# Weight loads of GpSimd two at a time and released by converted chunks, tiles on multiples of 128 bytes, step words read a step ahead, two turned tiles

## Chip, cores and metric

The kernel runs on one core of one Trainium2 chip. The metric is the device time of one execution in microseconds (us), lower is better. The kernel before took 732.25 us (median of 3 runs, 728.93 to 732.43). The times that the profile's rows show come from one further execution, of 731.6 us.

## The reference

`x` is 32 samples of 128 tokens by 512, `cond_8` is 32 rows of 8 numbers. All is float32.

```python
def _L0_cond_ref(x, w, W_base, b_base, As, Bs):          # 8 rank-16 updates, SCALING = 2
    out = jnp.einsum('btc,oc->bto', x, W_base) + b_base
    h = jnp.einsum('btc,erc->bter', x, As)
    lora = jnp.einsum('bter,eor,be->bto', h, Bs, w)
    return out + lora * SCALING

def _L1_cond_ref(x, opcode_onehot, W_up, b_up, W_gate, b_gate, W_down, b_down):
    expert = jnp.argmax(opcode_onehot, axis=-1)           # one of 8 experts for each sample
    wu, bu = (W_up[expert], b_up[expert])                 # and so for gate and down
    up = jnp.einsum('bsd,bhd->bsh', x, wu) + bu[:, None, :]
    gate = jnp.einsum('bsd,bhd->bsh', x, wg) + bg[:, None, :]
    hidden = jax.nn.silu(up) * gate                       # h = 1024
    return jnp.einsum('bsh,bdh->bsd', hidden, wd) + bd[:, None, :]

x = x + _L0_cond_ref(x, cond_8, ...)
x = x + _L1_cond_ref(x, cond_8, ...)
```

## The kernel before, in words

**First stage (0 to 140 us).** Eight groups of four samples go through the base product and the low-rank product. The result x1 goes to a scratch tensor in memory, once as it is and once turned. Meanwhile VectorE sorts the samples by expert and writes a table: the order of the samples (T_SAMPLE), a word for each step (T_WORD), the expert of each run (T_EXPERT), the number of runs and the first sample of each (T_START). A run is a row of samples with the same expert. With these inputs there are 8 runs; they start at the samples 0, 5, 9, 15, 21, 23, 25 and 30 of the sorted order.

**Second stage (from 140 us).** One step for each sample, 0 to 31, in that order. In step s TensorE makes four quarters for sample s (up and gate, each in two halves, 12 matmuls a quarter) and then the down product for sample s - 2 (24 matmuls). Every product is three matmuls, of a value split into a high and a low part: high by high, high by low, low by high (lines 909 to 911). So a step is 72 matmuls of 128x128 by 128x512, in the type float32r, 4 bytes an element. The stationary operand is the sample (x_split, hid_split); the moving operand is the weights w_hi and w_lo.

The weights of a run are 12 chunks of 128x1024: chunks 0 to 4 are "early", 5 to 7 "mid" (these eight are up and gate), 8 to 11 "down". A chunk is loaded into raw (0 to 5) or raw_late (6 to 11). ScalarE copies it to w_hi (line 516), VectorE subtracts to w_lo (line 692). w_hi and w_lo exist once, so a chunk is split between the last product that reads the old one and the first that reads the new one. When sample s + 1 starts a run, chunks 0 to 4 are split in step s; when sample s starts one, chunks 5 to 7 in step s; when sample s - 2 starts one, chunks 8 to 11 in step s. Steps 7, 11, 17, 23, 25 and 27 and the last product but one so split down chunks; steps 23 and 25 split mid and down chunks. The semaphores early_ready, mid_ready and down_ready count, for every sample, the chunks that are in w_lo (VectorE adds to them where nothing changes too); TensorE waits on them in weights_low.

**GpSimd** loads the chunks of the runs 1 to 7 and the bias rows, in the order of its own queue (lines 373 to 390): for each run r the bias and chunks 0 to 7 of run r + 1, then chunks 8 to 11 and the down bias of run r. A chunk's load waits for raw_early_free, raw_mid_free or raw_down_free, which VectorE raises in free_raw (line 708) behind a whole group of splits; the two parts of a run wait for hid_loaded (lines 378 and 385), the count of loads of hidden that have landed. SyncE's queue has the other transfers of a step: the result of s - 3, hidden of s - 1, x1 of s + 2, the residual of s - 1, and the store of hidden of s.

**Hidden's way.** VectorE multiplies (gated, line 794), turns in blocks of 32 (turn_hidden, line 801) into hid_turned, SyncE stores that to hid_scratch in memory and loads it into hid_t with the blocks exchanged; ScalarE and VectorE split it (hidden_high line 484, hidden_low line 808). The down product is added to a bank that VectorE has seeded with residual and down bias (seed_down, line 782).

**VectorE's order in a step**: split mid, seed_down, hidden_low, gated 0, turn 0, split down and chunks 0, 1, x1_low (line 716), gated 1, turn 1, split 2 to 4. ScalarE has a like order. Both read the word of step s, and that of s - 2, from the table at the start of step s (line 209).

**Where tiles lie.** `place` puts one tile behind the other in each partition and rounds each size up. The first byte is 16,512: w_hi and w_lo 49,152 bytes each, raw 24,576, bias 20,480, lora_w 128, base_b 16 (rounded to 32), table 324 (352), one 32, x1_0 2,048, and then l0_hi, l0_lo, xg, x_hi, x_lo and low; `over` lays x_split, hid_split, hidden and hid_turned on tiles of the first stage, at multiples of 2,048 bytes from their starts.

## Time and profile before

| | |
|---|---|
| Times (3 runs) | 732.25 us median, 728.93 to 732.43 |
| Profiled execution | 731.6 us, of it 729.9 span from the first to the last instruction |
| Mean granted TensorE clock | 0.974 |
| TensorE matmuls | 690.7 us busy (95%), 2891 |
| VectorE | 366.8 us (50%) |
| ScalarE | 302.0 us (41%) |
| GpSimd | 54.0 us (7%) |
| DMA | 146.50 MB, mean 201 GB/s |
| Chunk loads of GpSimd | 84 of 512 KB, median 11.0 us to landing for raw and 6.9 for raw_late |

A matmul's busy time overlaps the next one's, so TensorE's 95% says little of its pace: the starts of two matmuls, one behind the other, tell it. What is lost shows as gaps between the starts. VectorE and ScalarE are half idle, and count only where TensorE waits for one of them.

### The profile page before, as it was taken

What the parts mean: (1) busy time and instruction counts of PE and PEld (TensorE: products, weight loads), DVE (VectorE), ACT (ScalarE), POOL (GpSimd) and SP (SyncE); (2) the same over time, 40 slices, a digit from 0 to 9 for tenths busy, and PEclk for the clock granted to TensorE, in tenths of its full rate; (3) what the DMA queues carried; (4) which work ended last, traced back from release to release, by engine and by line L of the source; (5) the groups of instructions that cost most, each with busy time, mean ns of one, the idle gap of its engine ahead of it and who ended that gap; (6) DMA issues with size and microseconds to landing.
All of it is one profiled execution on the core that took longest, in us unless ns stands there. A gap on an engine that the chain in (4) does not pass through costs nothing.

```text
span 729.9 us, 11484 instructions
## 1 busy us (share of the span) xinstructions
PE 690.7 (95%) x2891; PEld 552.1 (76%) x2891; DVE 366.8 (50%) x499; ACT 302.0 (41%) x432; POOL 54.0 (7%) x109
## 2 busy tenths in 40 slices
PE   8999999999999979997999997999997989799987
PEld 5777888877888858885888885888886868588875
DVE  5867777524355156515335515326466662435523
ACT  5123224133364246434336424337383743435423
POOL 0000000010002100210000210000212120100010
PEclk9999999999999989998999999999998999899999
DMA  7198897688335953595333594332696969633263
GB/s 260 59 274 268 281 310 226 177 289 261 117 104 172 354 180 111 159 353 178 129 101 107 173 356 178 105 117 99 212 378 213 330 225 336 217 118 112 87 216 87
DMA packets 78276, 146.50 MB, mean 201 GB/s; under 512 B 7089, under 2 KB 42930, under 8 KB 76338
## 3 DMA queue, kind: packets, MB, share of 16 engines
q1 hardware_dynamic: 59040, 82.86, 36.4%
q0 software_dynamic: 13888, 54.53, 21.2%
q10 hardware_dynamic: 5330, 8.93, 3.7%
q14 instruction: 15, 0.12, 0.1%
q8 instruction: 3, 0.05, 0.0%
HBM read 104.35 MB, written 41.94 MB: 200 GB/s over the span
## 4 chain that ended last, share of the span: by engine, by line
PE 57%; DMA 23%; DVE 9%; issue 5%; SPq 2%; ACT 1%; DVEq 1%; POOLq 0%; POOL 0%; ACTq 0%
PE bank L909 19%; PE bank L911 19%; PE bank L910 19%; DMA late<-hid_scratch 10%; DMA bias<-l_b 7%; DMA hid_scratch<-late 4%; DVE hid_split L808 2%; DVE w_lo L692 1%; SPq L286 1%; DMA raw<-l_w 1%; DMA l_raw<-l_w 1%; DVE hidden L794 1%; DVE xg L752 1%; ACT hid_split L484 1%; DMA early<-x_scratch 1%
## 5 line engine op out<-in xcount | busy, mean ns | idle before, releaser
L909 PE MATMUL bank<-w_hi,hid_split 128*128 128x512 f32 x248 | 105.0, 424 | 29.9 <-DVE w_lo L692 29.9
L468 ACT ACTIVATE bank<-bias 128x512 f32 (+1 forms) x128 | 76.4, 598 | 130.6 <-DVE hidden L794 114.0
L909 PE MATMUL bank<-w_hi,x_split_even 128*128 128x512 f32 x264 | 104.5, 396 | 2.0 <-DVE x_split_even L692 2.0
L911 PE MATMUL bank<-w_hi,x_split_odd 128*128 128x512 f32 x264 | 104.4, 396 | 0.0
L910 PE MATMUL bank<-w_lo,x_split_even 128*128 128x512 f32 x264 | 104.4, 396 | 0.0
L910 PE MATMUL bank<-w_lo,hid_split 128*128 128x512 f32 x248 | 103.4, 417 | 0.0
L911 PE MATMUL bank<-w_hi,hid_split 128*128 128x512 f32 x248 | 103.0, 415 | 0.0
L909 PE MATMUL bank<-w_hi,x_split_odd 128*128 128x512 f32 x256 | 101.4, 396 | 0.3 <-DVE x_split_odd L692 0.3
L911 PE MATMUL bank<-w_hi,x_split_even 128*128 128x512 f32 x256 | 101.2, 396 | 0.0
L910 PE MATMUL bank<-w_lo,x_split_odd 128*128 128x512 f32 x256 | 101.2, 396 | 0.0
L794 DVE TENSOR_TENSOR hidden<-bank,early 128x512 f32<-128x512 f32 x64 | 44.1, 689 | 103.9 <-PE bank L911 103.8
L782 DVE TENSOR_TENSOR bank<-row,bias 128x512 f32<-128x512 f32 x32 | 22.4, 700 | 137.0 <-DMA bias<-l_b 75.2
L909 PEld LDWEIGHTS bank<-w_hi,hid_split 128*128 128x128 f32 x248 | 50.2, 202 | 45.0 <-DVE w_lo L692 28.6
L692 DVE TENSOR_TENSOR w_lo<-raw,w_hi 128x1024 fp32r<-128x1024 f32 x54 | 63.9, 1216 | 35.0 <-ACT w_hi L516 22.4
L484 ACT ACTIVATE hid_split<-late 128x1024 fp32r<-128x1024 f32 x31 | 32.9, 1061 | 112.3 <-PE bank L911 93.6
L909 PE MATMUL bank<-x_hi,l_hi 128*128 128x512 f32 x160 | 62.6, 391 | 0.5 <-DVE x_lo L692 0.5
L911 PE MATMUL bank<-x_hi,l_lo 128*128 128x512 f32 x160 | 62.2, 389 | 0.0
L910 PE MATMUL bank<-x_lo,l_hi 128*128 128x512 f32 x160 | 62.2, 389 | 0.0
L498 ACT ACTIVATE early<-bank 128x512 f32<-128x512 f32 x64 | 37.9, 592 | 57.2 <-PE bank L911 57.2
L909 PEld LDWEIGHTS bank<-w_hi,x_split_even 128*128 128x128 f32 x264 | 49.6, 188 | 14.4 <-issue 2.4
L911 PEld LDWEIGHTS bank<-w_hi,hid_split 128*128 128x128 f32 x248 | 50.0, 202 | 12.6
L910 PEld LDWEIGHTS bank<-w_lo,hid_split 128*128 128x128 f32 x248 | 50.3, 203 | 12.0
(99 smaller groups left out, 862.1 us busy)
## 6 DMA issues: line engine op xcount, KB each, us to landing
raw<-l_w POOLq DMA_DIRECT2D x42, 512.0 KB, 11.0
raw_late<-l_w POOLq DMA_DIRECT2D x42, 512.0 KB, 6.9
hid_scratch<-late SPq DMA_DIRECT2D x32, 512.0 KB, 3.5
late<-hid_scratch SPq DMA_DIRECT2D x124, 128.0 KB, 3.1
nat_scratch<-turned SPq DMA_DIRECT2D x32, 256.0 KB, 4.8
bias<-l_b POOLq DMA_DIRECT2D x8, 1024.0 KB, 7.9
row<-nat_scratch SPq DMA_DIRECT2D x32, 256.0 KB, 3.0
out<-row SPq DMA_DIRECT2D x32, 256.0 KB, 2.1
```

The source lines that it names most:

```text
L286: sp.dma_start(into[j * QUAD:(j + 1) * QUAD, :].rearrange("b (i m) -> b i m", i=NQ), quads[j]).then_inc(hid_loaded, 16)
L468: nc.scalar.activation(q_ps[q][:, :], bias[:, bass.ds((run % 2) * BIAS + q * N, N)], ACT.Copy).then_inc(q_seeded, 1)
L484: nc.scalar.activation(hid_hi[:, :].rearrange("p (k i a) -> p i k a", k=KH, i=NQ), hid_t[:, :].rearrange("p (i k a) -> p i k a", k=KH, i=N ...
L498: nc.scalar.activation(act_up[:, :], q_ps[2 * half][:, :], ACT.Silu).then_inc(silu_ready, 1)
L692: return nc.vector.tensor_tensor(lo, whole, hi.bitcast(F32), ALU.subtract)
L752: nc.vector.scalar_tensor_tensor(xk(xg[n], m), base_ps[m][:, :].rearrange("p (s t) -> p s t", s=GS), base_b[:, m:m + 1], xk(xg[n], m), ALU ...
L782: nc.vector.tensor_tensor(d_ps[n][:, :].rearrange("t (k i a) -> t k i a", k=KD, i=NQ), resid[:, :].rearrange("t (i k a) -> t k i a", k=KD, ...
L794: nc.vector.tensor_tensor(hidden[half][:, :], q_ps[2 * half + 1][:, :], act_up[:, :], ALU.mult).then_inc(h_ready, 1)
L808: nc.vector.tensor_tensor(hid_lo[:, :].rearrange(by_quad, k=KH, i=NQ), hid_t[:, :].rearrange("p (i k a) -> p i k a", k=KH, i=NQ), hid_hi[: ...
L909: nc.tensor.matmul(dst, still_hi, moving_hi, start=first and not onto, stop=False, skip_group_check=onto)
L910: nc.tensor.matmul(dst, still_hi, moving_lo, start=False, stop=False, skip_group_check=onto)
L911: return nc.tensor.matmul(dst, still_lo, moving_hi, start=False, stop=last, skip_group_check=onto)
```

## The change

Five things are changed.

- GpSimd's chunk loads no longer wait for the free counts that VectorE raised behind a group of splits (free_raw and the three semaphores are gone) but for the counts of w_lo themselves. From the third chunk of each part on, a load also waits until the chunk before the last has landed (wait_landed), and behind chunk 7 GpSimd waits until 6 and 7 have landed. The waits on hid_loaded are gone: the bias and chunk 0 of run r + 1 follow the seeds of the sample before run r, and chunks 8 to 11 of run r follow what is ahead of them in the queue.
- `place` rounds sizes and the first byte up to 128 in place of 32. The first byte is 16,512 in both kernels, and the tiles from w_hi to bias lie where they lay. Those behind lora_w move to multiples of 128.
- The word of a step also holds the run of two samples before (times 256), so one read is enough; ScalarE and VectorE read the word of step s + 1 in the middle of step s, into one of two registers.
- Two hid_turned tiles, with a store semaphore each, for even and odd samples. To make room there is one hidden tile in place of two, and cond and sort_rows share its place.
- In the last products VectorE waits for its own earlier count of down_ready before it adds to it.

```diff
-        at = [(nc.sbuf_base + 31) // 32 * 32]
+        at = [(nc.sbuf_base + ALIGN - 1) // ALIGN * ALIGN]
...
-                at[0] += (4 * cols + 31) // 32 * 32
+                at[0] += (4 * cols + ALIGN - 1) // ALIGN * ALIGN
...
         x1_0 = place("x1_0", D)
+        hidden_at = at[0]
+        hidden = place("hidden", N)
...
-        hid_turned, hid_t = over(xg_at + 4 * GS * D, "late_", [H, H])
+        hid_turned_0, hid_t = over(xg_at + 4 * GS * D, "late_", [H, H])
         x1_split_1, = over(xs_at, "x1_split_odd", [2 * D], F32R)
-        hidden = over(xs_at + 4 * 2 * D, "hidden", [N, N])
+        hid_turned_1, = over(xs_at + 4 * 2 * D, "late_odd", [H])
+        hid_turned = [hid_turned_0, hid_turned_1]
...
-                sp.dma_start(hid_dram[n], hid_turned[:, :]).then_inc(hid_stored, 16)
+                sp.dma_start(hid_dram[n], hid_turned[n][:, :]).then_inc(hid_stored[n], 16)
...
-            def wait_converted(c, runs_done):
-
-                free, size, index = group_of(c, raw_early_free, raw_mid_free, raw_down_free)
-                pool.wait_ge(free, runs_done * size + (index + 1))
+            def wait_converted(c, first_sample):
+
+                ready, size, index = group_of(c, early_ready, mid_ready, down_ready)
+                pool.wait_ge(ready, first_sample * size + (index + 1))
+
+            def wait_landed(c, run):
+
+                pool.wait_ge(raw_loaded[c], run * 16)
...
-                pool.wait_ge(raw_early_free, EARLY)
                 pool.wait_ge(x1_loaded[1], 16)
...
                 for c in range(EARLY):
+                    wait_converted(c, 0)
+                    if c >= 2:
+                        wait_landed(c - 2, 1)
                     load_chunk(expert, c)
                 load_bias(expert, BIAS)
-                pool.wait_ge(raw_mid_free, MID)
-                pool.wait_ge(hid_loaded, 16 * NQ)
+                pool.wait_ge(base_done, G * KD)
                 for c in range(EARLY, UG):
+                    wait_converted(c, 0)
+                    wait_landed(c - 2, 1)
                     load_chunk(expert, c)
+                wait_landed(UG - 2, 1)
+                wait_landed(UG - 1, 1)
...
-                        pool.wait_ge(hid_loaded, start * 16 * NQ)
+                        pool.wait_ge(q_seeded, start * 4)
                         pool.wait_ge(bias_loaded, r * 16 + 16)
                         load_bias(expert, ((r + 1) % 2) * BIAS)
                         for c in range(UG):
-                            wait_converted(c, r)
+                            wait_converted(c, start)
+                            if c >= 2:
+                                wait_landed(c - 2, r + 1)
                             load_chunk(expert, c)
+                        wait_landed(UG - 2, r + 1)
+                        wait_landed(UG - 1, r + 1)
                     expert = entry(pool, T_EXPERT, r, E - 1)
-                    pool.wait_ge(hid_loaded, start * 16 * NQ + 16 * NQ)
+                    start_before = pool.value_load(table[0:1, bass.ds(r + (T_START - 1), 1)], min_val=0, max_val=B)
                     for c in range(UG, CHUNKS):
-                        wait_converted(c, r - 1)
+                        wait_converted(c, start_before)
+                        if c >= UG + 2:
+                            wait_landed(c - 2, r)
                         load_chunk(expert, c)
...
-                word = entry(act, T_WORD, s, 255)
-                before = act.snap(entry(act, T_WORD, s - 2, 255) // 8) if start is None or start >= 3 else None
+                word = act.snap(words[n], min_val=0, max_val=WORD_MAX)
...
                 if not last:
+                    load_word(s + 1, 1 - n)
                     act.wait_ge(bias_loaded, next_run * 16 + 16)
...
-            def free_raw(c, samples_done):
-
-                ready, size, index = group_of(c, early_ready, mid_ready, down_ready)
-                dve.wait_ge(ready, samples_done * size + (index + 1))
-                dve.sem_inc(group_of(c, raw_early_free, raw_mid_free, raw_down_free)[0], 1)
...
-                if not first:
-                    dve.wait_ge(hid_turn_done, s * 2 + (half - 1))
-                nc.vector.tensor_tensor(hidden[half][:, :], q_ps[2 * half + 1][:, :], act_up[:, :], ALU.mult).then_inc(h_ready, 1)
-
-            def turn_hidden(s, half):
+                if half or not first:
+                    dve.wait_ge(hid_turn_done, s * 2 + half)
+                nc.vector.tensor_tensor(hidden[:, :], q_ps[2 * half + 1][:, :], act_up[:, :], ALU.mult).then_inc(h_ready, 1)
+
+            def turn_hidden(s, n, half, first=False):
 
                 dve.wait_ge(h_ready, s * 2 + (half + 1))
-                if half == 0:
-                    dve.wait_ge(hid_stored, s * 16)
+                if half == 0 and not first:
+                    dve.wait_ge(hid_stored[n], (s - n) * 8)
```

GpSimd's queue where it passes from chunk 7 of run r + 1 to chunk 8 of run r, before (ISA rows are register work and waits, l_w is the weights in memory, table the table of runs):

```order
L334 ISA [waits raw_mid_free]
L334 DMA raw_late<-l_w 128x1024
L376 UNCONDITIONAL_BRANCH
L209 ISA
L209 TENSOR_LOAD table
L209 ISA x2
L385 ISA
L349 ISA [waits hid_loaded]
L334 ISA [waits raw_down_free]
L334 DMA raw_late<-l_w 128x1024
```

The same place now:

```order
L339 ISA [waits raw_loaded5,mid_ready]
L339 DMA raw_late<-l_w 128x1024
L390 UNCONDITIONAL_BRANCH [waits raw_loaded7,raw_loaded6]
L214 ISA
L214 TENSOR_LOAD table
L214 ISA x2
L403 ISA
L403 TENSOR_LOAD table
L403 ISA x2
L354 ISA
L339 ISA [waits down_ready]
L339 DMA raw_late<-l_w 128x1024
```

In place of the wait on hid_loaded stand the landings of chunks 6 and 7, and each load has a count of w_lo and the landing of a chunk before it.

VectorE's queue behind the split of down chunks, up to x1_low, before (the last of the four down chunks, then the branch for chunks 0 and 1):

```order
L692 TENSOR_TENSOR w_lo<-raw_late,w_hi 128x1024 [waits hi_down_ready]
L711 ISA
L711 REGISTER_ALU [waits down_ready] x3
L837 UNCONDITIONAL_BRANCH [waits down_ready]
L839 UNCONDITIONAL_BRANCH
L842 ISA
L842 COMPARE_AND_BRANCH
```

The same place now:

```order
L720 TENSOR_TENSOR w_lo<-raw_late,w_hi 128x1024 [waits hi_down_ready]
L860 UNCONDITIONAL_BRANCH
L862 UNCONDITIONAL_BRANCH
L865 ISA
L865 COMPARE_AND_BRANCH
```

The four waits of free_raw behind a group are gone.

## Rows read from the trace of the kernel before

**Rows 1.** Windows of the second stage: from:to, us, busy (instructions), clock, DMA, GB/s

```profile
core 0: us, PE busy (x) PEld busy (x) DVE busy (x) ACT busy (x) POOL busy (x), PEclk, DMA share, GB/s
140.47:726.50 586.03, 553.84 (x2305) 442.38 (x2303) 267.43 (x313) 257.20 (x366) 51.81 (x98) 0.97 0.59 194
232.87:249.67 16.80, 16.80 (x73) 13.53 (x72) 5.31 (x7) 5.70 (x9) 2.64 (x5) 1.00 1.01 338
249.67:273.43 23.76, 19.16 (x73) 15.04 (x72) 9.65 (x11) 9.74 (x13) 2.65 (x5) 0.86 0.63 221
579.59:601.77 22.18, 18.62 (x74) 14.65 (x73) 13.15 (x14) 12.21 (x16) 6.35 (x12) 0.92 0.68 226
703.94:726.50 22.56, 18.57 (x73) 14.38 (x71) 9.70 (x10) 6.98 (x8) 0.02 (x1) 0.92 0.48 160
152.10:165.57 13.47, 11.47 (x48) 8.95 (x49) 3.46 (x6) 4.16 (x7) 2.60 (x5) 1.00 0.96 349
```

**Rows 2.** Waits of TensorE and VectorE: in total us, times, longest

```profile
PE bank L909 <- DVE w_lo L692: 29.9, 7, 4.8
...
DVE bank L782 <- DMA bias<-l_b: 75.2, 7, 15.6
```

**Rows 3.** Timeline, step 7, VectorE and TensorE: start, us, what, [idle before]

```profile
261.20 0.70 DVE L782 TENSOR_TENSOR bank<-row,bias 128x512 f32<-128x512 f32 x1 [15.33 <-DMA bias<-l_b]
...
264.39 4.59 DVE L692 TENSOR_TENSOR w_lo<-raw_late,w_hi 128x1024 fp32r<-128x1024 f32 x4
...
265.63 0.79 PE L909 MATMUL bank<-w_hi,hid_split 128*128 128x512 f32 x1 [4.60 <-DVE w_lo L692]
```

**Rows 4.** Timeline, steps 6 and 7, GpSimd

```profile
234.92 1.19 POOL L334 DMA_DIRECT2D raw_late<-l_w  x2
251.15 2.52 POOL L334 DMA_DIRECT2D raw_late<-l_w  x4 [15.04 <-DMA late<-hid_scratch]
253.99 0.54 POOL L344 DMA_DIRECT2D bias<-l_b  x1 [0.32 <-issue]
```

**Rows 5.** DMA issues at 700.57, 251.15, 230.94, 245.90: size, us to landing

```profile
raw_late<-l_w POOLq DMA_DIRECT2D x1, 512.0 KB, 3.8
...
raw_late<-l_w POOLq DMA_DIRECT2D x1, 512.0 KB, 4.8
...
raw<-l_w POOLq DMA_DIRECT2D x1, 512.0 KB, 8.4
...
hid_scratch<-late SPq DMA_DIRECT2D x1, 512.0 KB, 8.4
```

**Rows 6.** Timeline, VectorE, w_lo of chunks 0, 1 and of 6, 7

```profile
207.10 2.36 DVE L692 TENSOR_TENSOR w_lo<-raw,w_hi 128x1024 fp32r<-128x1024 f32 x2 [0.30 <-issue]
...
219.94 2.35 DVE L692 TENSOR_TENSOR w_lo<-raw_late,w_hi 128x1024 fp32r<-128x1024 f32 x2
```

**Rows 7.** Timeline, VectorE, step 25

```profile
583.46 2.35 DVE L692 TENSOR_TENSOR w_lo<-raw_late,w_hi 128x1024 fp32r<-128x1024 f32 x2
...
593.28 4.59 DVE L692 TENSOR_TENSOR w_lo<-raw_late,w_hi 128x1024 fp32r<-128x1024 f32 x4
```

**Rows 8.** Timeline, VectorE, step 1

```profile
164.06 0.71 DVE L801 STREAM_TRANSPOSE late<-hidden 128x512 f32<-128x512 f32 x1 [5.36 <-DMA hid_scratch<-late]
```

**Rows 9.** Timeline, ScalarE and VectorE, last products

```profile
709.80 1.06 ACT L484 ACTIVATE hid_split<-late 128x1024 fp32r<-128x1024 f32 x1 [7.87 <-PE bank L911]
...
712.32 4.63 DVE L692 TENSOR_TENSOR w_lo<-raw_late,w_hi 128x1024 fp32r<-128x1024 f32 x4
```

**Rows 10.** Timeline, TensorE: both stages, then behind the wait

```profile
113.27 0.39 PE L909 MATMUL bank<-x_hi,l_hi 128*128 128x512 f32 x1
...
123.47 0.39 PE L909 MATMUL bank<-low_hi,l_hi 128*128 128x512 f32 x1
...
394.16 0.40 PE L909 MATMUL bank<-w_hi,hid_split 128*128 128x512 f32 x1
...
401.86 0.40 PE L909 MATMUL bank<-w_hi,x_split_odd 128*128 128x512 f32 x1
...
267.08 0.63 PE L909 MATMUL bank<-w_hi,hid_split 128*128 128x512 f32 x1
...
269.64 0.63 PE L909 MATMUL bank<-w_hi,hid_split 128*128 128x512 f32 x1
```

More of the change, by code:

```diff
@@ L517, in weights_high, with load_word, switch @@
                       .then_inc(group_of(c, hi_early_ready, hi_mid_ready, hi_down_ready)[0], 1)
-            def switch(word, s, mid=(), down=(), ends=(), before=None):
-                run = word // 8
+            words = [act.alloc_register(f"act_word{n}") for n in range(2)]
+            def load_word(s, n):
+                act.reg_mov(words[n], entry(act, T_WORD, s, WORD_MAX))
+            def switch(word, s, mid=(), down=(), ends=()):
+                run, before = word // 8 % 32, word // 256
                 with act.If(word % 8 > 0):
@@ L550, in step @@
                     act.dma_start(x1[1][:, :], x1_dram[bass.ds(sample, 1)].rearrange("a p n -> p (a n)")).then_inc(x1_loaded[1], 16)
-                switch(word, s, down=() if start is not None and start < 3 else range(UG, CHUNKS), ends=() if last else range(0, 2), before=before)
+                switch(word, s, down=() if start is not None and start < 3 else range(UG, CHUNKS), ends=() if last else range(0, 2))
                 if not last:
+                    load_word(s + 1, 1 - n)
                     act.wait_ge(bias_loaded, next_run * 16 + 16)
@@ L760, in group @@
                         weight_low(c, chunk(raw, c % FIRST_RING), 0)
-                    for c in weights:
-                        free_raw(c, 0)
             for k in range(KD):
@@ L819, in last_hidden_low, with convert, load_word, switch @@
                                         x1_split[0][:, :].bitcast(F32).rearrange(by_quad, k=KH, i=NQ), ALU.subtract).then_inc(hid_lo_ready, 1)
-            def convert(run, index, chunks):
+            def convert(run, chunks):
                 for c in chunks:
                     weight_low(c, raw_chunk(c), run)
-                for c in chunks:
-                    free_raw(c, index)
-            def switch(word, s, mid=(), down=(), ends=(), before=None):
-                run = word // 8
+            words = [dve.alloc_register(f"dve_word{n}") for n in range(2)]
+            def load_word(s, n):
+                dve.reg_mov(words[n], entry(dve, T_WORD, s, WORD_MAX))
+            def switch(word, mid=(), down=(), ends=()):
+                run, before = word // 8 % 32, word // 256
                 with dve.If(word % 8 > 0):
@@ L832, in switch @@
                         with dve.If(word % 2 > 0):
-                            convert(run, s, mid)
+                            convert(run, mid)
                         with dve.Else():
@@ L837, in switch @@
                         with dve.If(word // 4 % 2 > 0):
-                            convert(before, s - 2, down)
+                            convert(before, down)
                         with dve.Else():
@@ L842, in switch @@
                         with dve.If(word // 2 % 2 > 0):
-                            convert(run + 1, s + 1, ends)
+                            convert(run + 1, ends)
                         with dve.Else():
@@ L854, in step @@
             def step(s, n, start=None, last=False):
-                word = entry(dve, T_WORD, s, 255)
-                before = dve.snap(entry(dve, T_WORD, s - 2, 255) // 8) if start is None or start >= 3 else 0
+                word = dve.snap(words[n], min_val=0, max_val=WORD_MAX)
                 if start != 0:
-                    switch(word, s, mid=range(EARLY, UG))
+                    switch(word, mid=range(EARLY, UG))
                 if start is None or start >= 2:
@@ L870, in step @@
                     dve.wait_ge(nat_stored, 16 * NQ * G)
-                turn_hidden(s, 0)
-                switch(word, s, down=() if start is not None and start < 3 else range(UG, CHUNKS), ends=() if last else range(0, 2), before=before)
+                turn_hidden(s, n, 0, start is not None and start < 2)
+                switch(word, down=() if start is not None and start < 3 else range(UG, CHUNKS), ends=() if last else range(0, 2))
                 if not last:
+                    load_word(s + 1, 1 - n)
                     x1_low(s + 1, 1 - n)
                 gated(s, 1, start == 0)
-                turn_hidden(s, 1)
+                turn_hidden(s, n, 1)
                 if not last:
-                    switch(word, s, ends=range(2, EARLY))
+                    switch(word, ends=range(2, EARLY))
+            load_word(0, 0)
             for s in range(4):
```

38 lines of the change are left out of this document (22 added, 16 removed).

## The prediction

> **What bounds the kernel now.** I read the windows over the second stage first. TensorE runs 2,304 matmuls there (the row counts a neighbour too) in 586.03 us, and a step without a weight change takes 16.80 us for its 72 [rows 1]. 32 such steps are 537.6 us, so 48.4 are lost. The reader is to see where. The first of the steps in which down weights change (step 7, from 249.67) takes 23.76 us and the fifth (step 25, from 579.59) 22.18; there are six, in steps 7, 11, 17, 23, 25 and 27. The last three products take 22.56 instead of 16.80, so 5.76 are lost there. Step 1 takes 13.47 for 48 matmuls that need 11.20, another 2.27 [rows 1]. Steps 0 and 2 lose 0.5 together. The rest, 39.9 us, is the six steps, 6.6 each on average. The granted clock of such a window is 0.86 or 0.92 [rows 1]: part of the loss is waiting, part is matmuls at the 1.2 GHz level behind it.
>
> Then the waits. TensorE waited 29.9 us in 7 spells for w_lo, the low halves of the weights; VectorE waited 75.2 us, in 7 spells too, for the down bias [rows 2]. The timeline of step 7 joins them. VectorE stands 15.33 us before the down seed (line 782) for the bias, and everything behind it in its queue (hid_lo, gated, turn) is late, so w_lo starts at 264.39, and TensorE, idle for 4.60 us, at 265.63 [rows 3]. GpSimd issued the four down chunks only from 251.15 and the bias at 253.99, though its last chunk of the next run had gone out at 236.1 [rows 4]: between them lies its wait on hid_loaded, 15.04 us. That one wait places the loss.
>
> **The change part by part.**
>
> *Loads released by w_lo counts, two in flight.* The wait on hid_loaded ahead of the down chunks goes; what holds them now is the landing of chunks 6 and 7 of the next run, queued ahead of them on GpSimd. Let P be the time from a chunk's issue to its landing with two in flight, so a pair of chunks each P. The rows have 3.8 us for the first of a group in a quiet stretch, 4.8 for one with a store beside it, and 8.4 for a chunk with the 1 MB bias ahead and seven chunks behind [rows 5]. I take 5.0, nearest the second, which has the traffic of a step beside it; bounds 3.8 and 8.4. Count from the start of the step before a run's first sample. Chunks 0 and 1 are split by about +10 (w_lo 207.10 to 209.46 in step 4, which began two steps before 232.87, at 199.27) and 6 and 7 by 6.2 us into the next step (222.29, where step 5 began at 216.07) [rows 6]. So chunks 0, 1 are issued at +10; 2, 3 at +15; 4 and 5 at +20 and +21; 6, 7 at +25 and +26; they land by +31; down chunks 8, 9 at +31; 10, 11 and the down bias at +36; all landed by +43. They are wanted from 3 x 16.8 = +50.4. All six waits go, with 7 us in hand. For runs of two samples (those from samples 21, 23) the chain has 33.6 us per run and needs 6P + 2 = 32: it keeps pace.
>
> What is late next in such a step? In a plain change step gated waits for 24 matmuls, 5.6 us, and with turn ends at 7.2; the first w_lo is ready at 8.4, wanted at 11.2. In steps 23 and 25 mid chunks are split first. In step 25 those ended at 585.81 [rows 7], and from the seed to the first down w_lo lie 3.19 us of unbroken VectorE work (261.20 to 264.39 [rows 3]), then 1.19 for itself. With 0.1 to 0.8 for branches between, the first down chunk is ready at 590.3 to 591.0, 10.7 to 11.4 into the step; TensorE asks at 11.2. That is up to 0.3 of waiting, or 0.6 if its matmuls get faster (below); I take 0.4 twice: +0.8. The later chunks come every 1.15 us (4.59 for four [rows 7]) against 1.4 of TensorE each.
>
> Loads spread over 35 us lie beside the round trip of hidden for longer. A 512 KB store took 8.4 us among chunks [rows 5]. If hidden_high slips by some 4 us, a plain step covers it and one that splits mid chunks not quite. Bounds 0 and 8 us over steps 21, 23 and 25; I take +1.0, near the plain case.
>
> *Two turned tiles.* In step 1 VectorE waited 5.36 us for the store of the first hidden [rows 8], and with it x_split of sample 2, which TensorE needed. Without the wait the turn starts at 158.7 and x_split ends 1.4 later, before TensorE wants it at 163.3: -2.3. The load of the first hidden was in time for a TensorE 2.3 us later; it could take back all of it, so bounds 0 and -2.3. One hidden tile in place of two adds a wait on VectorE's own earlier turn, which is ahead in its queue anyway: 0.
>
> *The last products.* The wait for the bias hides behind another one: ScalarE splits hidden only once down(29) is over, at 709.80, and w_lo starts at 712.32 [rows 9]. Without the bias -0.2; 5.5 stay.
>
> *Step words a step ahead, free_raw out.* Both save sequencer time at a step's start and put one table read ahead of x1_low. VectorE idles over 3 us in a plain step, which covers it: 0. If that cover went (steps 23, 25), it would be under 1 us each.
>
> *Tiles on multiples of 128 bytes.* Tiles up to bias stay put (the first at byte 16,512; w_hi and w_lo on a multiple of 128). Behind it, lora_w 128, base_b 32, table 352 and one 32 bytes put x1_0, l0, xg, x_split, x_hi and hid_split 32 bytes past a multiple. So in the second stage the moving operand (w) is on a multiple and the stationary (x_split, hid_split) 32 past it; in the first both are 32 past. The pitch differs: 45 matmuls in 10.20 us (226.7 ns) in the first stage, 33 in 7.70 (233.3) in the second [rows 10]. The form doesn't explain it, as the last of the 45 move low_hi, 512 in a row like w. At the 1.2 GHz level the pitch is 2.56 / 6 = 426.7 [rows 10], 512 columns exactly, so the surplus at 2.4 GHz (13.4 and 20.0 over 213.3) looks like two reads of the buffer in each other's way. What separates the stages is whether both operands have the same offset; afterwards they have it in both. I forecast 226.7 in both: 2,304 less some 10 cold ones x 6.67 ns = -15.3. Bounds: -15.3 - 30.9 - 7.7 = -53.9 if the surplus goes wholly in both stages, and +3.8 if it is a moving operand on a multiple that costs (the first stage's 576 matmuls x 6.67 ns). The value is that of the nearest row.
>
> The Trainium skill, "TensorE: Matmul & The Clock Gate", Step-by-step, says that the streaming operand and the weight load have a read port each, so that loading the next weights takes nothing from the running matmul. By that rule the placing is worth 0 and the time is the first rival's; no row settles it, since the rule leaves the difference of the stages open.
>
> Sum: profiled execution 731.6 (span 729.9 and 1.7 around it) - 39.9 - 2.3 - 0.2 + 0.8 + 1.0 - 15.3 = 675.7. The median shown is 0.65 above the profiled one, inside the runs' scatter of 3.5; I give 676.
>
> **The rivals.**
> 1. The placing does nothing: 675.7 + 15.3 = 691. For it: the stages differ in banks and loops too, and no row shows an operand moved. Against: I find nothing else that fits a pitch so constant within each.
> 2. The surplus goes in part or whole: 637 to 668. For it: the cold pitch shows that the array needs only 213.3. Against: no row at 2.4 GHz is below 226.7.
> 3. Moving operands on a multiple are what costs: 691 + 3.8 = 695. It fits the two pitches as well as the forecast does, but has no reason behind it.
> 4. The chain of pairs is slower, P of 6.5 to 7.5: each of the two short runs falls 7 to 13 us behind (6P + 2 - 33.6), 15 to 27 for both, less 7 in hand: 8 to 20 us back, 684 to 696, or with rival 1 up to 711.
> 5. Slower than before: GpSimd's chain of landings becomes the bound. At P = 8.4 a short run needs 52 us against 33.6, so two steps wait 18 each; in the other four the bias lands 10 us into the step, 5.5 lost each: 691 + 58 = 749. It breaks even with 731.6 at P of about 8. For it: 8.4 is in the rows, and 512 KB pieces in pairs pay their latency each time. Against: that chunk had 1 MB before it; without, 4.8.
>
> **How the numbers follow.** Forecast 0.43, rival 1 0.33, rival 2 0.08, rival 3 0.05, rival 4 0.07, rival 5 0.04. The forecast's own range is 671 to 682, rival 1's 686 to 697. To hold 8 in 10 the range runs from 662 to 701. A measurement tells 0.5% (3.7 us) from no change. Faster is all but rival 5 and a hair: 0.95; same 0.01; slower 0.04.
>
> **What would show it.** Windows of 72 matmuls at the six steps: 16.3 to 17 us, granted clock 1.00, and VectorE's wait for the bias gone. On GpSimd chunks 2 to 11 one by one, the down bias issued some 26 us after chunk 0; landings of 4 to 5.5 us. Matmul pitch 226.7 in both stages, or 233.3 still in the second (rival 1), or in both (rival 3). Step 1 at 10.9 us. A wait of some 4 us before down(30) stays. I am wrong if TensorE waits at steps 25 and 27 for w_lo behind raw_late, or if the pitch stays.

## The result, and the profile after

The changed kernel takes 693.87 us (median of 4 runs, 691.3 to 695.75), the kernel before on the same chip 731.87 (728.93 to 732.43): a ratio of 0.9486, 95% interval 0.9439 to 0.9533. It is faster by 38 us. The forecast was 676, so 18 us of what was forecast did not come.

The windows of the kernel after, with the same columns as [rows 1]: a stretch of one step's length that holds step 7's down products, step 25, step 27, then steps 0 and 1.

```profile
257.22:273.54 16.32, 16.32 (x74) 13.52 (x73) 9.29 (x12) 8.02 (x13) 0.99 (x2) 1.00 0.56 177
540.90:565.26 24.36, 18.60 (x73) 14.91 (x72) 13.10 (x15) 12.35 (x16) 5.29 (x10) 0.86 0.84 265
581.59:608.66 27.07, 19.50 (x74) 15.51 (x72) 10.05 (x12) 9.85 (x13) 4.24 (x8) 0.81 0.64 208
142.25:154.53 12.28, 11.04 (x49) 8.82 (x47) 5.59 (x10) 3.44 (x6) 1.05 (x2) 1.00 0.69 194
154.53:165.54 11.01, 11.01 (x48) 9.12 (x49) 3.36 (x5) 4.16 (x7) 1.14 (x3) 1.00 0.90 296
```

A plain step takes 16.32 us, not 16.80: 72 matmuls at 226.67 ns. Of the six steps with a weight change (7, 11, 17, 23, 25 and 27) four take just that. Step 25 takes 8.0 us more, step 27 takes 10.8 more. So the loss did not spread: it sits in the two steps that follow the runs of two samples. The waits say for what (total, times, longest), to be held against [rows 2]:

```profile
PE bank L934 <- DVE w_lo L720: 17.3, 3, 7.6
...
DVE bank L802 <- DMA bias<-l_b: 39.6, 5, 17.9
```

Three waits for w_lo are left of seven: steps 25 and 27, and the tail. The first two on TensorE:

```profile
557.71 0.79 PE L934 MATMUL bank<-w_hi,hid_split 128*128 128x512 f32 x1 [5.76 <-DVE w_lo L720]
...
600.19 0.80 PE L934 MATMUL bank<-w_hi,hid_split 128*128 128x512 f32 x1 [7.57 <-DVE w_lo L720]
```

VectorE's timeline in steps 25 and 27 has the picture of [rows 3] again, the seed held by the down bias and w_lo right behind the turn:

```profile
553.37 0.70 DVE L802 TENSOR_TENSOR bank<-row,bias 128x512 f32<-128x512 f32 x1 [6.25 <-DMA bias<-l_b]
...
556.47 4.59 DVE L720 TENSOR_TENSOR w_lo<-raw_late,w_hi 128x1024 fp32r<-128x1024 f32 x4
...
595.85 0.70 DVE L802 TENSOR_TENSOR bank<-row,bias 128x512 f32<-128x512 f32 x1 [17.91 <-DMA bias<-l_b]
```

GpSimd's timeline of one short run (a run of two samples) shows why the bias is late:

```profile
508.80 0.53 POOL L345 DMA_DIRECT2D bias<-l_b  x1 [3.28 <-issue]
509.49 1.20 POOL L339 DMA_DIRECT2D raw<-l_w  x2 [0.16 <-issue]
518.17 0.53 POOL L339 DMA_DIRECT2D raw<-l_w  x1 [7.48 <-DMA raw<-l_w]
...
532.95 0.53 POOL L339 DMA_DIRECT2D raw_late<-l_w  x1 [1.35 <-DMA raw<-l_w]
541.21 1.20 POOL L339 DMA_DIRECT2D raw_late<-l_w  x2 [7.73 <-issue]
...
547.83 0.54 POOL L349 DMA_DIRECT2D bias<-l_b  x1 [0.25 <-issue]
550.49 0.53 POOL L345 DMA_DIRECT2D bias<-l_b  x1 [2.11 <-issue]
```

From one run's bias (508.80) to the next (550.49) pass 41.7 us, while two steps last 32.6. So this run falls 9 us behind. Chunk 2 goes out 8.7 us behind the first pair, and 8.3 us pass from chunk 7 to the first down chunks: GpSimd waits for 6 and 7 to land (5.9 and 6.0 us) with no other load of its own in flight, then spends 2.2 us on table reads. The issues at 509.49, 518.17 and 523.98, with the us to landing:

```profile
raw<-l_w POOLq DMA_DIRECT2D x1, 512.0 KB, 8.1
...
raw<-l_w POOLq DMA_DIRECT2D x1, 512.0 KB, 5.1
...
raw<-l_w POOLq DMA_DIRECT2D x1, 512.0 KB, 6.4
```

In the long runs the chain has time. Over all 84 chunk loads one lands in 5.0 us (raw) and 5.6 (raw_late) in the median; in the kernel before it took 11.0 and 6.9.

### The profile page after: what moved, and what is told of

Same layout as the page of the kernel before. It is cut to its first block, busy times and chain, and to the rows that moved or that the text cites. A ratio compares the mean times of both kernels' runs of the same rounds, so it can differ in the third digit from the quotient of the medians.

```text
span 694.1 us, 11211 instructions
## 1 busy us (share of the span) xinstructions
PE 666.7 (96%) x2891; PEld 546.1 (79%) x2891; DVE 366.4 (53%) x500; ACT 299.5 (43%) x432; POOL 54.0 (8%) x109
## 4 chain that ended last, share of the span: by engine, by line
PE 64%; DMA 21%; DVE 5%; issue 4%; SPq 2%; POOLq 1%; ACT 1%; DVEq 0%; POOL 0%; ACTq 0%
PE bank L934 22%; PE bank L935 21%; PE bank L936 21%; DMA raw<-l_w 12%; DMA raw_late<-l_w 5%; DMA x_scratch<-xg 3%; DMA l_raw<-l_w 1%; DVE xg L774 1%; DMA bias<-l_b 1%; DMA nat_scratch<-turned 1%; SPq L242 1%; DVE turned L747 1%; DVE w_lo L720 1%; POOLq L214 1%; DVE x_lo L720 0%
## 5 line engine op out<-in xcount | busy, mean ns | idle before, releaser
L934 PE MATMUL bank<-w_hi,hid_split 128*128 128x512 f32 x248 | 99.7, 402 | 17.3 <-DVE w_lo L720 17.3
L934 PE MATMUL bank<-w_hi,x_split_even 128*128 128x512 f32 x264 | 102.7, 389 | 0.0
L935 PE MATMUL bank<-w_lo,x_split_even 128*128 128x512 f32 x264 | 102.7, 389 | 0.0
L936 PE MATMUL bank<-w_hi,x_split_odd 128*128 128x512 f32 x264 | 102.7, 389 | 0.0
L934 PE MATMUL bank<-w_hi,x_split_odd 128*128 128x512 f32 x256 | 99.7, 389 | 1.2 <-DVE x_split_odd L720 1.2
L935 PE MATMUL bank<-w_lo,x_split_odd 128*128 128x512 f32 x256 | 99.6, 389 | 0.0
L936 PE MATMUL bank<-w_hi,x_split_even 128*128 128x512 f32 x256 | 99.6, 389 | 0.0
L935 PE MATMUL bank<-w_lo,hid_split 128*128 128x512 f32 x248 | 99.0, 399 | 0.0
L936 PE MATMUL bank<-w_hi,hid_split 128*128 128x512 f32 x248 | 98.7, 398 | 0.0
L934 PEld LDWEIGHTS bank<-w_hi,hid_split 128*128 128x128 f32 x248 | 48.2, 194 | 28.7 <-DVE w_lo L720 14.2
L802 DVE TENSOR_TENSOR bank<-row,bias 128x512 f32<-128x512 f32 x32 | 22.4, 699 | 89.9 <-DMA bias<-l_b 39.6
L936 PEld LDWEIGHTS bank<-w_hi,x_split_odd 128*128 128x128 f32 x264 | 49.6, 188 | 10.3
L828 DVE TENSOR_TENSOR hid_split<-late,hid_split 128x1024 fp32r<-128x1024 f32 x31 | 37.9, 1222 | 37.4 <-ACT hid_split L504 37.4
```

The lines of the kernel that those rows point to most:

```text
L802: nc.vector.tensor_tensor(d_ps[n][:, :].rearrange("t (k i a) -> t k i a", k=KD, i=NQ), resid[:, :].rearrange("t (i k a) -> t k i a", k=KD, ...
L828: nc.vector.tensor_tensor(hid_lo[:, :].rearrange(by_quad, k=KH, i=NQ), hid_t[:, :].rearrange("p (i k a) -> p i k a", k=KH, i=NQ), hid_hi[: ...
L934: nc.tensor.matmul(dst, still_hi, moving_hi, start=first and not onto, stop=False, skip_group_check=onto)
L935: nc.tensor.matmul(dst, still_hi, moving_lo, start=False, stop=False, skip_group_check=onto)
L936: return nc.tensor.matmul(dst, still_lo, moving_hi, start=False, stop=last, skip_group_check=onto)
```

## The experiments

**What the operands' places do.** The first run is a small kernel of its own, the other two are the kernel before with its tiles elsewhere.

> A small kernel of its own: none of the reference's work is done, only 648 matmuls of 128x128 by 128x512 in float32r, 24 for each of 25 pairs of byte offsets of the moving and the stationary operand past a multiple of 512, one line for each pair. Theory of equal offsets: a pair with both at 0 or both at 32 has a pitch of 226.7 ns, a pair 32 apart (0 and 32, 32 and 0, 0 and 96) 233.3; pairs 64 or 128 apart tell the period. Rival, multiples: any pair whose stationary operand is on a multiple of 64 has 226.7, whatever the moving one has. Rival, moving: any pair with the moving operand at 0 has 233.3.

```diff
+for n in range(24):
+    args, flags = one(n, 0, 64)
+    got = nc.tensor.matmul(*args, **flags)  # moving at 0, stationary at 64 bytes
```

The timeline of TensorE; the starts of neighbouring rows lie 24 matmuls apart. Lines 114, 135, 141 and 144 are moving 0 with stationary 0, 64, 128 and 256 bytes. The last row is cut off by the end of the window shown:

```profile
24.50 5.61 PE L114 MATMUL bank<-moving,still 128*128 128x512 f32 x24
29.95 5.74 PE L117 MATMUL bank<-moving,still 128*128 128x512 f32 x24
...
63.39 5.75 PE L135 MATMUL bank<-moving,still 128*128 128x512 f32 x24
...
74.59 5.74 PE L141 MATMUL bank<-moving,still 128*128 128x512 f32 x24
80.17 5.61 PE L144 MATMUL bank<-moving,still 128*128 128x512 f32 x24
85.62 4.58 PE L147 MATMUL bank<-moving,still 128*128 128x512 f32 x19
```

Inside each group the pitch is 226.65 ns for 0/0 and for 0/256, but 233.35 for 0/64 and 232.6 for 0/128. Equal offsets of 32/32 and 64/64 give 226.65 and 226.7; 32/64 and 64/32 give 233.3. So the place of one operand against the other counts, and a distance of zero or 256 bytes is fast in all but one of the pairs tried. Being on a multiple of 128 is not enough. The exceptions are several: 32/16 and 32/48 are fast, 16/16 is 230 at distance zero, 16/48 is 228, and 64/0 is 229 where 0/64 is 233. So this is a table, not yet a law.

> The kernel before with sizes and first byte rounded to 128 alone. If the placing is worth what the two pitches say: second stage at 226.7 ns, 732 - 15.3 = 716.6, ratio 0.979, all six waits of some 6.6 us still there. Rival, the new pitch came from something else in the change: 732, pitch 233.3.

```diff
-        at = [(nc.sbuf_base + 31) // 32 * 32]
+        at = [(nc.sbuf_base + 127) // 128 * 128]
...
-                at[0] += (4 * cols + 31) // 32 * 32
+                at[0] += (4 * cols + 127) // 128 * 128
```

Measured 724.81 us, ratio 0.99 (0.9867 to 0.9933), 6.6 us less and not the 15.3 expected. The pitch did fall to 226.67 in all plain steps. But the wait for w_lo, 29.9 us before [rows 2], is now 35.7:

```profile
PE bank L909 <- DVE w_lo L692: 35.7, 7, 5.7
```

TensorE reaches the same wait sooner and waits longer, which takes back 5.8 us; step 7's gap is 5.64 us between two starts instead of 4.99. Behind the longer gaps more matmuls run at the 1.2 GHz level (mean granted clock 0.967 instead of 0.974): beyond the waits the six steps lose 16.0 us here and 13.9 in the kernel before. The first stage also ended 1.8 us later. Where another chain sets the step, a faster matmul gives nothing.

> The kernel before with every tile 32 bytes past a multiple of 128. Theory of equal offsets: 226.7 ns in both stages, about 716. Rival, multiples of 64 or 128 are what counts: 233.3 in the second stage (or in both), 732 or up to 736.

```diff
-        at = [(nc.sbuf_base + 31) // 32 * 32]
+        at = [(nc.sbuf_base + 127) // 128 * 128 + 32]
...
-                at[0] += (4 * cols + 31) // 32 * 32
+                at[0] += (4 * cols + 127) // 128 * 128
```

In one run both stages ran at 226.67 ns with every tile 32 bytes past a multiple, while the time was 728.46 us and not the 716 expected, with a wait for w_lo of 39.6. This decides for equal places against multiples. The prediction's rivals 1 (the placing does nothing) and 3 (a moving operand on a multiple costs) fall; rival 2 (the surplus goes further) too, as nothing ran below 226.6.

The Trainium skill, "TensorE: Matmul & The Clock Gate", Step-by-step, has a read port each for the moving operand and the weight load. Taken as "placing is worth 0" it disagrees with the pitches of 226.65 and 233.35 measured above; which port or buffer they meet in no run here shows.

**The wait on hidden alone.**

> The kernel before with one thing of the change: GpSimd's three waits for landed hidden tiles go (the one ahead of the first mid chunks becomes a wait for the end of stage one, the one ahead of the next run's bias a wait for the seeds of the run's first sample, the one ahead of the down chunks nothing). Groups of chunks still go out in bursts, tiles lie where they lay, one turned tile. Theory A (removing that wait is what the six steps gained; the limit of two in flight gave nothing): all six change steps fall to about 16.8 us, 39.9 less, and bursts cost 0 to 3 in steps 1 and 2: 690 to 694 us. TensorE's pitch stays at 233.3 ns. Beside it the placing alone gave 6.6 us; the two together then give more than their sum, since 731.9 - 40 - 7 = 685 and the kernel with both and no limit took 678.6. Theory B (bursts delay x and hidden so that the limit was needed, as in the steps of the kernel before with 8.4 us a store): two or more of the change steps keep 2 to 5 us each, 697 to 710 us.

```diff
-                pool.wait_ge(hid_loaded, 16 * NQ)
+                pool.wait_ge(base_done, G * KD)
...
-                        pool.wait_ge(hid_loaded, start * 16 * NQ)
+                        pool.wait_ge(q_seeded, start * 4)
...
-                    pool.wait_ge(hid_loaded, start * 16 * NQ + 16 * NQ)
```

Measured 699.62 us, ratio 0.9561 (0.9528 to 0.9593). Steps 7, 11, 17 and 27 take 16.80 us. Windows of step 7 and step 23:

```profile
251.12:267.92 16.80, 16.80 (x73) 13.53 (x72) 9.40 (x11) 9.21 (x13) 0.53 (x1) 1.00 0.33 99
520.74:542.13 21.39, 18.53 (x73) 14.57 (x72) 16.08 (x17) 12.02 (x16) 5.81 (x11) 0.92 1.00 331
```

Step 23 loses 4.6, with the DMA engines busy all through it, steps 22 and 25 lose 1.2 together, and step 2 takes 18.43 (16.90 before). The three edits to one queue give 34 of the six steps' 39.9. Of the two theories each is right in a part. Theory A has what the six steps gained, but its range ended at 694. The time lies in theory B's range, though B wanted 2 to 5 us left in two or more of the six steps and one has it. A burst does delay the transfers beside it: behind the issue of four chunks and two bias rows (494.57 to 500.23) the residual took 12.2 us to land, and in step 22 VectorE stood 12.62 us for it.

```profile
511.94 0.70 DVE L781 TENSOR_TENSOR bank<-row,bias 128x512 f32<-128x512 f32 x1 [12.62 <-DMA row<-nat_scratch]
```

How that delay reaches TensorE's wait in step 23 (2.86 us for w_lo) was not followed link by link.

**The limit of two in flight.**

> The changed kernel; GpSimd no longer waits for both chunks 6 and 7 before chunk 8, chunk 8 waits for 6 and 9 for 7, and the two table reads between them are made ahead of the run's part. Theory: the waits of steps 25 and 27 (8.0 and 10.8 us) are the chain of landings, 41.7 us for a run of two samples against 32.6; without the drain of 9 us between 7 and 8 it is some 36, so the bias of the down part lands some 5 us earlier in step 25 and 10 in step 27: 12 to 18 us less, 677 to 682. Rival, the memory's own rate for three short runs in a row is the bound (270 GB/s and the rest): under 4 us less, 690 or more.

```diff
-                        wait_landed(UG - 2, r + 1)
-                        wait_landed(UG - 1, r + 1)
...
+                        for c in range(UG, UG + 2):
+                            wait_converted(c, start_before)
+                            wait_landed(c - 2, r + 1)
+                            load_chunk(this, c)
```

Measured 687.23 us, ratio 0.9396 (0.9362 to 0.943), between the two ranges expected. Step 25's wait is gone; step 27's is not (a gap of 7.1 us), and the chain still took 41.8 us. From a run's bias to its down bias passed 37.4 us instead of 39.0, but the reads ahead of the next run's bias took 4.4 instead of 2.7. A rolling window of two moved work about without making the chain shorter; with the 6.6 us goes a down bias sent at 541.99 instead of 547.83.

> The kernel after with the rolling landings of the experiment before (no drain of chunks 6 and 7, table entries read early) and now three chunks in flight instead of two: each load waits for the landing of the third before it. With two in flight the short runs' chain took 41.8 us from bias to bias where 32.6 are there, and step 27 still waited 7.1 us. Theory A, the limit of two sets this chain: with three it falls to 33 to 37 us, step 27's gap to under 2 us, the time to 680 to 683 us (687.2 less 4 to 7). Theory B, the 16 DMA engines set it (they were busy 95% of the stretch with two in flight, at 295 to 301 GB/s): each chunk then takes 7 to 9 us from issue to landing instead of 5 to 6.5, the chain stays at 40 to 42 us, and the time within 2 us of 687.2.

The edit shown stands on that of a_roll, and the down chunks wait by threes as well:

```diff
-                            if c >= 2:
-                                wait_landed(c - 2, r + 1)
+                            if c >= 3:
+                                wait_landed(c - 3, r + 1)
```

Measured 677.34 us, ratio 0.9255 (0.9206 to 0.9303), 9.9 less than with two. That is theory A, and better than its range. No change step waits. The chain of the same run:

```profile
498.99 0.53 POOL L345 DMA_DIRECT2D bias<-l_b  x1 [4.06 <-issue]
...
528.24 0.54 POOL L349 DMA_DIRECT2D bias<-l_b  x1 [0.25 <-issue]
532.13 0.53 POOL L345 DMA_DIRECT2D bias<-l_b  x1 [3.35 <-ACT bank L494]
```

It takes 33.1 us instead of 41.8, and what ends it is ScalarE's seed of the run's first sample: the chain now waits for the work. The window from 505 to 545 us of a_roll, then of a_three (DMA share and GB/s are the last two columns), shows that the share of 0.95 which theory B rested on was no limit:

```profile
505.00:545.00 40.00, 40.00 (x178) 33.14 (x177) 28.33 (x31) 26.04 (x36) 7.04 (x14) 1.00 0.95 298
```

```profile
505.00:545.00 40.00, 40.00 (x178) 33.13 (x177) 28.33 (x31) 26.47 (x36) 8.98 (x17) 1.00 1.02 350
```

The kernel after had 0.84 and 279 there. So the busy share is no share of the rate: 0.95 went with 298 GB/s here and 0.96 with 349 in step 1 of the kernel before [rows 1]. That the engines count as busy while a packet is open, moving bytes or not, is my reading of it, and no run shows it by itself. The Trainium skill, "SBUF — State Buffer", "A bandwidth-pool intuition that's wrong", gives about 358 GB/s between the memory and one core. The 350 over 40 us lies close below that, but shorter stretches of the same run lie above, as 413 GB/s over 5 us, so 358 was no ceiling here:

```profile
507.00:512.00 5.00, 5.00 (x24) 4.14 (x23) 2.01 (x3) 3.96 (x5) 1.05 (x2) 1.00 1.03 413
```

> The kernel after with no wait for a landing at all on GpSimd's queue: a chunk's load waits only for the conversions that free its own tile. So everything of the change stays but the limit of two in flight. Theory A (the limit costs the short runs and pays in the ordinary ones, where x, hidden and residual loads land late behind a burst, as the 8.4 us of the kernel before): steps 25 and 27 wait under 1 us each, but the six steps at an ordinary change take 2 to 5 us longer each again: 690 to 710 us. Theory B (the limit gives nothing, what gains is the earlier release and the alignment): no step but the tail waits, 676 to 682 us. If the 16 DMA engines are what sets the short runs, step 27 waits 5 to 8 us here too.

```diff
                         for c in range(UG):
                             wait_converted(c, start)
-                            if c >= 2:
-                                wait_landed(c - 2, r + 1)
                             load_chunk(expert, c)
-                        wait_landed(UG - 2, r + 1)
-                        wait_landed(UG - 1, r + 1)
...
```

(The waits of the first run and of the down chunks go in the same way.) Measured 678.64 us, ratio 0.9282 (0.9231 to 0.9333). No change step waits. Theory A's 690 to 710 is refuted: the ordinary changes do not need the limit. What the bursts cost is in step 2, 18.87 us instead of 16.32, where TensorE waits 2.26 us for the split of the first hidden:

```profile
178.07 0.49 PE L923 MATMUL bank<-w_hi,hid_split 128*128 128x512 f32 x1 [2.26 <-DVE hid_split L817]
```

With the landing waits out altogether the time falls by 15.2 us from the changed kernel's. With three in flight it falls by 16.5; the two do not differ by more than their intervals, so what three is worth over none is read from step 2 alone.

> The kernel after, with the 1 MB bias of each run from the third on cut to its first 128 of 2048 columns (64 KB; the rest of the tile keeps an older run's values, so those samples are computed with a wrong bias). It is the part of the short runs' chain that the 1 MB ahead costs: chunk 2 went out 8.7 and 9.4 us behind chunks 0 and 1, against 4.9 in my sum. If the bias is what delays it, chunk 2 follows 4.5 to 5.5 us behind, the chain of a short run falls from 41.7 us to 36 to 38, step 25 takes 16.3 to 19 us and step 27 18 to 22 (24.4 and 27.1 in the kernel after): 680 to 687 us. If it is not (the pairs and the drain alone), the chain stays above 40 and both steps above 23: 692 to 694.

```diff
-                row = l1_b[bass.ds(run_expert, 1), 0:4 * N].to_broadcast([P, 4 * N])
+                row = l1_b[bass.ds(run_expert, 1), 0:N // 4].to_broadcast([P, N // 4])
```

694.22 us in one run. Chunk 2 followed 6.0 us behind the pair instead of 8.7, but the chain took 42.4 us and steps 25 and 27 24.8 each. The 1 MB is not the cause: what chunk 2 gained, the later pairs and the gap ahead of the down chunks took back. This expectation missed.

**The small terms.**

> The kernel after with the next step's table word read behind the conversion of x1 on both engines instead of ahead of it (VectorE: the subtraction of x1 first, then the word; ScalarE: the seeds and the copy of x1 first, then the word). My reading: step 0 took 12.28 us instead of the 10.9 of 48 matmuls at 226.7 ns, 1.2 of it a wait for the low half of x1, and the read ahead of it is 0.5 to 0.6 of this: step 0 takes 11.5 to 11.9, all other steps are unchanged, 693.0 to 693.6 us. Rival, the read is not the cause and the low half comes late because ScalarE's half does: step 0 stays at 12.1 to 12.4.

```diff
-                    load_word(s + 1, 1 - n)
                     x1_low(s + 1, 1 - n)
+                    load_word(s + 1, 1 - n)
```

Step 0 took 11.66 us instead of 12.28, as expected (one run, 693.23 us). ScalarE's read moved in the same way. VectorE ahead of step 1, in the kernel after and with the word behind:

```profile
152.59 0.71 DVE L821 STREAM_TRANSPOSE late<-hidden 128x512 f32<-128x512 f32 x1 [4.01 <-DMA nat_scratch<-turned]
153.78 0.69 DVE L720 TENSOR_TENSOR x_split_odd<-early,x_split_odd 128x512 fp32r<-128x512 f32 x1 [0.49 <-issue]
```

```profile
152.28 0.71 DVE L821 STREAM_TRANSPOSE late<-hidden 128x512 f32<-128x512 f32 x1 [3.98 <-DMA nat_scratch<-turned]
152.91 0.65 DVE L720 TENSOR_TENSOR x_split_odd<-early,x_split_odd 128x512 fp32r<-128x512 f32 x1
```

> The kernel after with one turned tile instead of two: the first turn of a step waits again for the store of the step before. The prediction's term: 2.3 us in step 1, where the turn waited 5.36 us for that store in the kernel before, and nothing in any other step: step 1 takes 13 to 13.5 us instead of 11.0 and the time is 696.0 to 696.5 (look for the wait, not the time). Rival, stores that take longer beside the short runs' loads (8.4 us in the kernel before, in the steps 24 to 27) now hold the turn back there too: a further 0.5 to 3 us in steps 24 to 27. Other rival, the tile's place (the second lies 128 bytes from a multiple of 256) matters to nothing: same matmul pitch of 226.7 ns.

```diff
-        hid_turned = [hid_turned_0, hid_turned_1]
+        hid_turned = [hid_turned_0, hid_turned_0]
...
-                    dve.wait_ge(hid_stored[n], (s - n) * 8)
+                    dve.wait_ge(hid_stored[1 - n], (s + n) * 8)
```

692.32 us in one run. Step 1 took 11.3 us and step 2 16.46, against 11.01 and 16.33: the second tile is worth 0.4, not 2.3. The wait for the store is there but short:

```profile
163.12 0.71 DVE L821 STREAM_TRANSPOSE late<-hidden 128x512 f32<-128x512 f32 x1 [2.89 <-DMA hid_scratch<-late]
```

It was 5.36 in [rows 8]. With fewer chunks beside it the store lands earlier, so most of step 1's 2.3 us was already gained by the queue. Each of the two edits alone takes away the same wait: with two tiles and no limit (a_burst) step 1 took 11.02 us, with one tile and neither edit (b_release) 13.78.

**Beyond both kernels.**

> The kernel with three in flight (677.3 us), and two more edits: each step's table word is read behind the conversion of x1 (took 0.6 off step 0), and at the end hidden(30) is split into the tiles x_split, which TensorE has left by then, so that it waits for ScalarE and VectorE no more after down(29); hidden(31) goes into hid_split in its place. The gap ahead of down(30) was 4.38 us, and about 8 to 14 matmuls behind it ran at 427 ns instead of 227, 1.6 to 2.8 us. Expected: no gap there, -6.0 to -7.2, with -0.6: 669.5 to 671 us. Rival, down(31) now waits instead (its split starts only once down(29) has left hid_split, and its two conversions take 1.2 us each beside a down(30) of 5.4): a gap of 0.5 to 3 us ahead of down(31), 671 to 674.

Of its edits only that of TensorE's last products is shown:

```diff
-            down(B - 2, 0)
-            down(B - 1, 1, x1_split[0], x1_split[1])
+            down(B - 2, 0, x1_split[0], x1_split[1])
+            down(B - 1, 1)
```

675.45 us (674.02 to 677.17), ratio 0.9231 (0.9206 to 0.9256): 1.9 less than a_three instead of 6.3 to 7.8. TensorE's gap shrank only from 4.38 us to 3.84. Hidden was ready, but w_hi of the last run's down chunks was queued behind the eviction of down(29) on ScalarE:

```profile
654.52 0.60 ACT L531 ACTIVATE row<-bank 128x512 f32<-128x512 f32 x1 [6.61 <-PE bank L943]
655.47 2.00 ACT L543 ACTIVATE w_hi<-raw_late 128x1024 fp32r<-128x1024 f32 x2 [0.35 <-issue]
```

I had named the wait that ended last, not the one just under it.

> The version of the run before (three in flight, word behind x1, hidden(30) split into the tiles x_split; 675.45 us), with one move more at the end: ScalarE's conversion of the last run's four down chunks stands ahead of its eviction of down(29), not behind. The gap of 3.84 us ahead of down(30) was then no longer the split of hidden but this: the eviction of down(29) ended at 655.1, the four w_hi followed from 655.47, the first w_lo from 656.56 and down(30) from 657.93. Each conversion waits only for down(29) to have left its own chunk, so moved ahead they run beside down(29) and the first w_lo is ready when it ends. Expected: gap under 0.5 us, -3.4 to -3.8 us: 671.5 to 672.5 us. Rival, the last of the four (free only when down(29) ends) and the eviction behind it now hold down(31) or its seed: a gap of 1 to 3 us ahead of down(31), 672.5 to 675.

```diff
             split_hidden_high(B - 2, hid_t, x1_split[0], ug_used, (B - 1) * UG)
-            finish(B - 3, 1)
...
             last_down(B - 2)
+            finish(B - 3, 1)
```

671.43 us (670.99 to 672.58), ratio 0.9168 (0.9135 to 0.9202), with no gap ahead of down(30). The rival came true in small as well: 1.6 us are lost ahead of down(31), where the seed and the split of the last hidden, landed late, are waited for.

```profile
660.47 0.50 PE L941 MATMUL bank<-w_hi,hid_split 128*128 128x512 f32 x1 [1.22 <-DVE bank L809]
```

## Why the prediction came out as it did

The direction and the mechanism of the gain held; the size missed by 18 us, nearly all of it in one step. The range of 662 to 701 holds the time by luck: the forecast's own range, 671 to 682, does not, and what stretched it upward is mainly rival 1 (686 to 697), which was false. The prediction's own sign of being wrong, TensorE waiting at steps 25 and 27 for w_lo, came true.

- **The wait that places the loss** (GpSimd's wait on hid_loaded): right. Taking it away alone gives 34 us at these steps.
- **Placing, -15.3:** right in place and size. The plain step fell from 16.80 to 16.32 us, in every step. But the term adds up only because the waits went with it; alone it gave 6.6.
- **"For runs of two samples ... the chain has 33.6 us per run and needs 6P + 2 = 32: it keeps pace":** this is the step that failed. The chain took 41.7 us, 9.7 more than the sum, and two steps of the new pitch are 32.6, not 33.6. About half of the 9.7 is P. The 5.0 fits the median of all loads, not those of the short run: its twelve took 5.8 on average, 8.1 and 9.5 for the two behind the 1 MB bias, 5.1 to 6.4 for the next six, 3.8 to 5.5 for the down chunks (though with the bias cut, in a_bias, the chain was no shorter). With 5.8 the sum would give 36.8. The other half, 4.9, is what lies between landings and next issues, some 0.7 us each time and 2.2 for the table reads ahead of the down chunks, and that each part ends with its last chunk, issued 1.9 and 1.4 us behind the one before. From the issue of the first pair to that of the down pair, four pairs, passed 31.7 us, 7.9 a pair. The sum also let the chain run on through the drain ahead of the down chunks, with 2 us for all else; from 532.95 to 541.21 that place alone cost 8.3.
- **The margin of 7 us:** it hid the delay of the run from sample 21 (step 23 has no wait), and not that of the runs from 23 and 25, whose loads queue behind it: 8.0 us in step 25, 10.8 in step 27, 18.8 in all. Rival 4 had said 8 to 20 back and 684 to 696 us for a chain that falls behind, at P of 6.5 to 7.5. It had the true time and was given a chance of 0.07, but it too had only half of the cause: at the measured 5.8 its own formula gives 3.2 us per run (36.8 less 33.6), 6.4 for two, which the 7 in hand would have hidden.
- **+0.8 and +1.0 for w_lo and contention in steps 21, 23, 25:** not there in 21 and 23, and in 25 nothing is left of them once the longer wait is gone (16.32 us in a_three).
- **Step words at 0:** wrong by 0.6 us in step 0. The cover of over 3 us is that of a plain step; in step 0 VectorE turns late, behind the stores of the first stage, and has none. The bound "under 1 us" held.
- **Two turned tiles, -2.3:** step 1 did come to 11.0 us, but the second tile carried 0.4 of it. The rest came from the queue.
- **Tail, -0.2:** the 4.4 us gap stayed, as said. The 0.2 did not come: from the first start of down(29) to the end of the last product pass 22.16 us, and 22.56 less placing would be 22.08.

In numbers: 675.7 + 8.0 + 10.8 - 1.8 (the two additions that did not come) + 1.0 (step 0 took 12.28 us, 11.31 by the sum) + 1.8 (the first stage, untouched, ended at 142.25 instead of 140.47; it lay between 140.0 and 143.0 in these runs) = 695.5, against 695.75 for the profiled execution.

The three edits that matter do not add. Release alone gives 31.6 us and placing alone 6.6, 38.2 together. With both, the second turned tile, release by w_lo counts and no limit, the gain is 51.8. Of the 13.6 more, 8.7 is the part of placing that waits swallow, 5.7 are steps 22, 23 and 25, and 2.4 step 1; against them stand 0.9 in step 0, 0.9 in step 2, and a first stage that ended 1.4 later. Which of the other edits cured steps 22, 23 and 25 was not tried alone. The limit of two took 15.2 back.

## What to carry to other kernels

Count a chain of loads from issue to issue, not from issue to landing. Add the slower of each pair, the drain where the chain changes what it loads, and the queue's own reads, and set the sum against the shortest run, not the usual one. A limit on loads in flight has to leave the shortest run in pace: here two gave 694 us (687 without the drain), three 677 and none 679, so the limit gained next to nothing and could cost much. Before crediting a faster engine, remove the wait that swallows it.

## What the hardware showed that I had not expected

- Matmuls of 512 columns in float32r ran every 226.65 ns when moving and stationary operand lay the same number of bytes past a multiple of 256 (except 16/16, 230), and mostly every 231 to 234 when not (but 64/0, 16/48, 32/16 and 32/48 every 227 to 229). 0/64 cost as much as 0/128, and 0/256 nothing.
- A DMA share of 0.95 at 298 GB/s looked full and had room: one more chunk in flight made it 350 GB/s. From 500 to 580 us the median landing was 5.8 us (raw) and 6.8 (raw_late) instead of 6.5 and 5.3.
- Cutting a 1 MB broadcast load to 64 KB at the head of a chain of twelve 512 KB loads did not shorten the chain (42.4 us against 41.7, one run).
